# A vision-transformer layer on eight cores: token and bias rows loaded instead of spread, and several orders of work exchanged

**Profiler page.** The page is one execution under the profiler, slowest core; times in us unless marked ns, Lnnn a source line. Parts: engine busy times, 40 slices in busy tenths (PEclk is TensorE's granted clock), DMA queues, the critical chain, the costliest instruction groups (busy, mean ns, idle before and its releaser), DMA issues.

```text
span 56.3 us, 1775 instructions; the slowest of 8 cores (55.3 to 56.3 us)
## 1 busy us (share of the span) xinstructions
PE 48.4 (86%) x560; PEld 38.1 (68%) x560; DVE 31.5 (56%) x95; ACT 25.9 (46%) x75; POOL 30.7 (55%) x61
## 2 busy tenths in 40 slices
PE   0999999999999989999998989999999997964200
PEld 0999965658884646788796779798899784832100
DVE  1240473325995886777884460294854189776630
ACT  2600000034003228087878978366579954595300
POOL 3997933700891243250799488788890014167700
PEclk9999999999999999999999999999999999999995
DMA  0297899998100000000000100000000000000033
GB/s 0 70 155 166 209 303 315 373 351 256 50 0 0 17 0 0 0 0 0 0 0 0 23 0 0 0 12 0 0 12 0 0 0 0 12 6 0 20 114 88
DMA packets 1711, 3.59 MB, mean 64 GB/s; under 512 B 206, under 2 KB 805, under 8 KB 1702
## 3 DMA queue, kind: packets, MB, share of 16 engines
q1 hardware_dynamic: 1702, 3.47, 21.9%
HBM read 3.16 MB, written 0.31 MB: 62 GB/s over the span
## 4 chain that ended last, share of the span: by engine, by line
PE 50%; DVE 24%; issue 15%; POOL 2%; DVEq 2%; ACT 1%; POOLq 0%; ACTq 0%
PE ps L809 10%; PE ps L748 6%; PE ps L715 5%; PE ps L704 5%; PE ps L614 5%; DVE st L871 5%; PE ps L763 4%; DVE h L920 3%; DVE mv L877 3%; PE ps L736 2%; DVE st L863 2%; POOL rstd L326 2%; PE ps L784 2%; PE ps L729 2%; DVE zscale L985 2%
## 5 line engine op out<-in xcount | busy, mean ns | idle before, releaser
L326 POOL TENSOR_TENSOR rstd<-above,powers 111x1 f32<-111x1 f32 (+1 forms) x9 | 5.0, 555 | 10.0 <-DVE above L886 9.5
L614 PE MATMUL ps<-wraw,xg 128*111 128x256 f32 (+1 forms) x36 | 8.9, 388 | 0.1
L614 PEld LDWEIGHTS ps<-wraw,xg 128*111 128x111 f32 (+1 forms) x36 | 5.8, 172 | 2.5 <-issue 1.4
L395 ACT ACTIVATE musig_t<-ps 2x111 f32<-2x111 f32 (+1 forms) x3 | 0.7, 247 | 13.3 <-PE ps L657 13.3
L809 PE MATMUL ps<-ones 128*128 128x128 f32 x24 | 5.5, 426 | 1.4 <-POOL ones L347 1.4
L704 PE MATMUL ps<-hT,wa 128*128 128x111 f32 (+1 forms) x48 | 6.2, 278 | 0.2 <-ACT KK L411 0.2
L704 PEld LDWEIGHTS ps<-hT,wa 128*128 128x128 f32 x48 | 5.7, 191 | 0.9 <-issue 0.9
L809 PEld LDWEIGHTS ps<-ones 128*128 128x128 f32 x24 | 5.2, 331 | 1.4 <-issue 1.4
L411 ACT ACTIVATE KK<-ps,bkm,consts_sb 128x111 f32<-128x111 f32 (+1 forms) x12 | 4.2, 434 | 2.0 <-PE ps L704 2.0
L936 DVE TENSOR_REDUCE mx<-ps 101x16 f32<-101x592 f32 x4 | 3.1, 775 | 2.4 <-PE ps L736 2.3
L715 PE MATMUL ps<-wa,hT 128*37 128x128 f32 x64 | 4.4, 277 | 0.0
(11 more groups left out here) (116 smaller groups left out, 102.9 us busy)
## 6 DMA issues: line engine op xcount, KB each, us to landing
wraw<-w_proj SPq DMA_DIRECT2D x2, 384.0 KB, 6.2
wa<-w_attn SPq DMA_DIRECT2D x1, 768.0 KB, 8.6
xc<-x_cols SPq DMA_DIRECT2D x2, 333.0 KB, 7.1
wa<-w_attn SPq DMA_DIRECT2D x1, 256.0 KB, 9.0
ft<-ffn_t SPq DMA_DIRECT2D x1, 256.0 KB, 8.9
out<-res SPq DMA_DIRECT2D x2, 112.0 KB, 1.9
xc<-x_cols SPq DMA_DIRECT2D x1, 222.0 KB, 4.3
consts_sb<-consts SPq DMA_DIRECT2D x1, 93.0 KB, 2.4
```

Of the source, the lines that this page charges most:

```text
L326: ins = pool.tensor_tensor(rstd[n][0:r, t:t + 1], above[n][0:r, t:t + 1], powers[0:r, 1:2], ALU.pow)
L614: mm = pe.matmul(ps[0:PROJ_COLS[t], bank_of["proj", t, 0], 0:D], xg[t][:, k, :], wraw[:, k, :], start=(t > 0 and k == 0), stop=(t == 0 and ...
```

**Timings so far.**

| what | before |
|---|---|
| time, median of 2 runs | 58.08 us (57.83 to 58.33) |
| the profiled execution: its time, its span | 57.88 us, 56.3 us |
| TensorE busy, instructions | 48.4 us (86%), 560 |
| VectorE busy | 31.5 us (56%) |
| ScalarE busy | 25.9 us (46%) |
| GpSimd busy | 30.7 us (55%) |
| moved by DMA | 3.59 MB |
| chain that ended last | TensorE 50%, VectorE 24%, issue 15% |

**Task.**

```python
z = layernorm(patches, ln1_g, ln1_b) @ W_proj + b_proj
h = concat([cls_token, layernorm(z, ln2_g, ln2_b)]) + pos_emb     # 37 rows x 256 per image
x = layernorm(h)                                                  # no gain, no shift
Q, K, V = (x @ W.T + b for each of q, k, v)                       # 16 heads of 16
s = Q K^T / 4, masked to k <= q, minus (q - k)
h = h + softmax(s) V @ Wo.T + bo
x = layernorm(h)
h = h + int8_product(x, ffn)   # rows of x and columns of ffn rounded to int8 by their largest value
```

**Patch.** Gain, positions and output bias come from the host already spread over 112 rows and are loaded (`token_rows`, 344,064 bytes, and `bo_rows`, 114,688 bytes, in place of 57,408 and 2,048 bytes); the products and copies that spread them go. GpSimd adds the two parts of the positions. VectorE takes the sums of the output weights and of the bias, which ScalarE took. The scaling of tile 2 is split between ScalarE and GpSimd. The patches of tile 0 are loaded first, and the projection weights in three loads instead of two. On TensorE the bias product of the projection goes ahead of the transposes of tile 0, the transposes of tiles 1 and 2 and the rows of tile 1 change places with their neighbours, five of the six products of `proj(2)` stand ahead of `ht(0)`, and two ones-products stand around `norm_rows(2)`. `v(0)` and `q(0)` change places, and `qt(2)` and `ff(1)`. The last `ot` and the last `qt` are split into halves in two banks.

```diff
 # sync engine: loads
+            load_columns(0)
             sp.dma_start(consts_sb[:], consts).then_inc(s_const, 16)
             sp.dma_start(rowv[:], row_vecs).then_inc(s_rowv, 16)
-            load_columns(0)
-            for part in range(2):
+            for part in range(3):
...
-            sp.dma_start(toks[:], token_source).then_inc(s_toks, 16)
             load_columns(1)
+            sp.dma_start(tokr[:].rearrange("p a d -> p (a d)"), token_rows).then_inc(s_tokr, 16)
             load_columns(2)
             sp.dma_start(wa[:, 0:3].rearrange("p w k d -> p (w k d)"), w_attn[:, 0:3 * DC * D]).then_inc(s_wqkv, 16)
             sp.dma_start(wa[:, 3].rearrange("p k d -> p (k d)"), w_attn[:, 3 * DC * D:]).then_inc(s_wo, 16)
+            sp.dma_start(bo[:], bo_rows).then_inc(s_bo_load, 16)
 # GpSimd
+            pool.wait_ge(s_tokr, 16)
+            pool.tensor_tensor(pos[:], tokr[:, 1, :], tokr[:, 2, :], ALU.add).then_inc(s_pos, 1)
+            deviation_of_patches(1)
             root(2, 0)
-            scaled_patches(2)
-            deviation_of_patches(1)
+            pool.wait_ge(s_h, 1)
+            last_scaled_half()
             root(3, 0)
 # ScalarE
+            def first_scaled_half():
+                t = TILES - 1
+                act.wait_ge(s_xc[t], 16)
+                for k in range(KC // 2):
+                    act.activation(xg[t][:, k, :], xc[t][:, k, :], ACT.Copy,
+                                   scale=sm[:, G1 + k:G1 + k + 1]).then_inc(s_xg_half, 1)
...
             musig_evac(0)
             sc_evac()
-            token_evac()
+            first_scaled_half()
             musig_evac(1)
-            bo_evac()
+            musig_evac(2)
             ht_evac(0)
-            musig_evac(2)
-            output_sums()
             k_evac(0)
+            v_evac(0)
+            ht_evac(1)
             q_evac(0)
-            ht_evac(1)
-            v_evac(0)
 # TensorE
-    ... ("ht", 0), ("k", 0), ("q", 0), ("ht", 1), ("v", 0), ("k", 1)]
+    ... ("ht", 0), ("k", 0), ("v", 0), ("ht", 1), ("q", 0), ("k", 1)]
-    ... ("qt", 1), ("ff", 0), ("qt", 2), ("ff", 1), ("ff", 2)])
+    ... ("qt", 1), ("ff", 0), ("ff", 1), ("qt", 2), ("ff", 2)])
+            def ones_products(n, k_bank):
+                for _ in range(n):
+                    pe.matmul(ps[:, k_bank, 0:P], ones[:], ones[:], start=True, stop=True)
...
+            projection_bias()
             turned_rows(0)
-            projection_bias()
             proj(0, 0)
             proj(0, 1)
             norm_rows(0)
-            token_rows()
+            turned_rows(1)
             centre(0)
-            turned_rows(1)
             proj(1, 0)
             proj(1, 1)
+            norm_rows(1)
             turned_rows(2)
-            norm_rows(1)
-            bo_rows()
             centre(1)
             proj(2, 0)
+            proj(2, 1, range(KC // 2, KC - 1))
             ht(0)
+            proj(2, 1, range(KC - 1, KC))
+            ones_products(1, SCORE + 1)
             norm_rows(2)
-            proj(2, 1)
+            ones_products(1, SCORE + 1)
             centre(2)
 # VectorE
             scaled_patches(1)
+            moments(1, 1)
+            variance(1, 1)
             moments(2, 0)
+            patch_moments(1)
             variance(2, 0)
             above_eps(2, 0)
-            moments(1, 1)
-            variance(1, 1)
             gain2(0)
-            patch_moments(1)
             tokens(0)
...
             moments(1, 2)
+            moments(2, 1)
             variance(1, 2)
+            variance(2, 1)
             patch_moments(2)
+            above_eps(2, 1)
             norm3(0)
-            moments(2, 1)
-            variance(2, 1)
-            above_eps(2, 1)
             gain2(1)
...
-            ffn_largest()
+            bias_sum()
             norm3(2)
+            weight_sums()
             row_max(0)
             shifted(0)
+            row_max(1)
+            shifted(1)
+            ffn_largest()
             ffn_quantum()
-            row_max(1)
             ffn_inverse()
-            shifted(1)
             totals(0)
...
             deviation(2)
+            largest(2)
             row_mean_of(2)
-            largest(2)
             quantum(2)
             inverse(2)
             quantise(2)
             feed_forward(0)
             feed_forward(1)
+            last_turned_half()
             feed_forward(2)
+            def last_turned_half():
+                t = TILES - 1
+                dve.wait_ge(s_qt_mm, t + 2)
+                dve.tensor_scalar(qT[:, t, 1, 0:ROWS[t]], ps[:, bank_of["qt", t, 1], P:P + ROWS[t]], -ROUND, None,
+                                  ALU.add).then_inc(s_qt_half, 1)
+            def bias_sum():
+                dve.wait_ge(s_bo_load, 16)
+                dve.tensor_reduce(bsum[:], bo[:], AX.X, ALU.add).then_inc(s_bo, 1)
+            def weight_sums():
+                dve.wait_ge(s_wo, 16)
+                dve.tensor_reduce(wsum[:], wa[:, 3], AX.X, ALU.add).then_inc(s_wsum, 1)
```

More of the change, by code:

```diff
@@ L65, in build_program @@
     consts = given("consts", [P, N_SMALL + P + N_MASKS])
-    row_vecs = given("row_vecs", [1, 3 * D])
-    token_source = given("token_source", [TOKENS + 2, D + MAXR])
+    row_vecs = given("row_vecs", [1, D])
+    token_rows = given("token_rows", [MAXR, 3 * D])
+    bo_rows = given("bo_rows", [MAXR, D])
     w_attn = given("w_attn", [P, 4 * DC * D])
@@ L88, in build_program @@
     rep = sb("rep", [P, P], BF16)
-    rowv = sb("rowv", [1, 3 * D])
-    toks = sb("toks", [TOKENS + 2, D + MAXR])
+    rowv = sb("rowv", [1, D])
+    tokr = sb("tokr", [MAXR, 3, D])
     pos = sb("pos", [MAXR, D])
-    gain = sb("gain", [MAXR, D])
     bo = sb("bo", [MAXR, D])
@@ L109, in build_program @@
     bsum = sb("bsum", [MAXR, 1])
-    summed = sb("summed", [P, D])
     woc = sb("woc", [P, DC, D + 1])
@@ L152, in build_program @@
     res = sb("res", [P, TILES, D])
-    s_rowv, s_const, s_toks = sem("s_rowv"), sem("s_const"), sem("s_toks")
-    s_wproj = [sem("s_wproj0"), sem("s_wproj1")]
+    s_rowv, s_const, s_tokr, s_bo_load = sem("s_rowv"), sem("s_const"), sem("s_tokr"), sem("s_bo_load")
+    s_wproj = [sem(f"s_wproj{part}") for part in range(3)]
     s_wqkv, s_wo, s_ffn = sem("s_wqkv"), sem("s_wo_load"), sem("s_ffn")
@@ L162, in build_program @@
     s_vchain, s_pchain = sem("s_vchain"), sem("s_pchain")
+    s_xg_half = sem("s_xg_half")
     s_xg = [sem(f"s_xg{t}") for t in range(TILES)]
@@ L166, in build_program @@
     s_sel, s_wsum, s_wmean, s_woc = sem("s_sel"), sem("s_wsum"), sem("s_wmean"), sem("s_woc")
-    s_clear, s_spread, s_bo_mm, s_pos, s_gain, s_bo, s_masks = (sem("s_clear"), sem("s_spread"), sem("s_bo_mm"), sem("s_pos"),
-                                                                 sem("s_gain"), sem("s_bo"), sem("s_masks"))
+    s_clear, s_pos, s_bo, s_masks = sem("s_clear"), sem("s_pos"), sem("s_bo"), sem("s_masks")
     s_ones, s_fscale, s_fqt, s_fq_mm, s_fq = (sem("s_ones"), sem("s_fscale"), sem("s_fqt"), sem("s_fq_mm"),
@@ L176, in build_program @@
     s_quantum, s_row_scale, s_devm = sem("s_quantum"), sem("s_row_scale"), sem("s_devm")
+    s_qt_half = sem("s_qt_half")
     s_fs_mm, s_fsb = sem("s_fs_mm"), sem("s_fsb")
@@ L196, in imgs @@
         return slice(lo, lo + TILE_IMGS[t])
-    PE_ORDER = ([("proj", 0), ("proj", 1), ("proj", 2), ("ht", 0), ("k", 0), ("q", 0), ("ht", 1), ("v", 0), ("k", 1)]
+    PE_ORDER = ([("proj", 0), ("proj", 1), ("proj", 2), ("ht", 0), ("k", 0), ("v", 0), ("ht", 1), ("q", 0), ("k", 1)]
                 + [("score", 0), ("ht", 2), ("q", 1), ("k", 2), ("score", 1), ("pt", 0), ("q", 2), ("v", 1), ("pv", 0)]
@@ L203, in build_program @@
                 + [("ot", 0), ("ot", 1), ("pt", 3), ("wo", 0), ("ot", 2), ("pv", 3), ("wo", 1), ("ot", 3), ("fq", 0)]
[1 row of a table removed]
[1 row of a table added]
     MUSIG_BANK = (OUT_BANK, SCORE + 1, SCORE + 2)
     TURNED_BANK = ((SCORE, SCORE + 2), (SCORE + 1, SCORE + 2), (SCORE + 3, SCORE))
-    SPREAD_BANK, BO_BANK = SCORE + 3, SCORE + 2
     HOME = {("ht", 2, 0): 7, ("q", 1, 0): 5, ("k", 2, 0): 6, ("pt", 0, 0): 7, ("pt", 0, 1): 5, ("q", 2, 0): 6,
@@ L212, in build_program @@
     IDLE = {("qt", 0): 1}
+    HALVES = (("ot", BLOCKS - 1), ("qt", TILES - 1))
     bank_of, before, holder = {}, {}, {}
@@ L215, in build_program @@
     for unit in PE_ORDER:
-        for part in ((0, 1) if unit[0] == "pt" else (0,)):
+        for part in ((0, 1) if unit[0] == "pt" or unit in HALVES else (0,)):
             if unit[0] == "score":
@@ L236, in load_columns @@
                              x_cols[:, KC * FIRST[t]:KC * (FIRST[t] + ROWS[t])]).then_inc(s_xc[t], 16)
+            load_columns(0)
             sp.dma_start(consts_sb[:], consts).then_inc(s_const, 16)
             sp.dma_start(rowv[:], row_vecs).then_inc(s_rowv, 16)
-            load_columns(0)
-            for part in range(2):
-                half = KC // 2
```

(87 more changed lines are left out.)

**Outcome.** Run time went down by 1.2%.

| what | before | after |
|---|---|---|
| time, median | 57.95 us (57.66 to 58.72) | 57.23 us (56.95 to 57.72) |
| ratio | | 0.9877, 95% interval 0.9838 to 0.9915 |
| profiled execution: its time, its span | 57.88 us, 56.3 us | 57.56 us, 56.0 us |
| TensorE busy | 48.4 us | 47.4 us |
| ScalarE busy | 25.9 us | 24.7 us |

What follows compares the result with a forecast made beforehand. TensorE was taken as the limit from about 7 us until the attention products end; 1.0 us net from its front plus 0.1 us at the end gave 58.08 - 1.1 = about 57.0 us, range 56.3 to 57.9 us.

Steps and rivals of the forecast that it cites:

- TensorE as the limit: From about 7 us until the attention products end, TensorE bounds the kernel; work taken from its order in front shortens the path.
- the sum of TensorE's work: Front of TensorE's order: 1.76 us of spreading products out, 0.76 us of ones-products in, net gain 1.0 us.
- 1.08 and 0.68 us of products: TensorE's front: the token and gain pair (11.49 to 12.57 us) and the bias product, counted as taken out.
- 0.76 us of ones-products: TensorE's front: two ones-products put in, at most 0.38 us each, counted against the gain.
- the values between keys and queries: TensorE's order in front: values placed there give the rows of tile 1 more time; no size of its own.
- VectorE's moments: Front: the moments of tile 1 come sooner, so TensorE should not wait longer for VectorE; no size of its own.
- No transpose or projection should wait longer for VectorE: TensorE's front after the reordering: no added waits for VectorE, so the net 1.0 us holds.
- Several microseconds before its first reader: Front loads: the larger token load has several microseconds before anything reads it.
- Weight and bias sums on VectorE: Ahead of the first row maximum: weight sums, 0.69 us, fall into VectorE's wait for the scores, or nearly so.
- The end: Last tile: mean (0.22 us) leaves the largest value's way, 0.45 us copy halved, VectorE's half late; 0.1 us gain counted.
- The start: Three weight loads and the front's load order change little, since the ones-products at the start end at the same time.

**Why the prediction came out near, and where its sum was wrong.**

**The main cause.** The kernel became 0.72 us faster (57.95 to 57.23 us) because the transposes of tiles 1 and 2 moved into two waits of TensorE, 0.74 and 0.50 us long, in which it waits for ScalarE to copy what the next product reads: the row of mean and deviation, and at the first place a second operand too. Before, products that spread token, gain and bias rows filled those waits. Loading the rows freed the places; putting the transposes there made it pay. Neither half gained anything without the other: with the rows loaded and the products out, all else as before, the ratio was 1.0049 (1.0009 to 1.0088), and with the whole change but the transposes at their old places 1.0037 (1.0006 to 1.0068). From the product that turns mean and deviation of tile 0 into a row to the last step on VectorE the kernel before takes 42.16 us; with the products out it takes 42.34 us (+0.18, none of it in the front: the third centring comes 11.05 us behind the start of the stretch in both), with everything else but the transposes 42.80 us (+0.46), and with the transposes moved too 41.42 us (-1.38, on cores that did not wait for their patches). The sum is -0.74 us. With the moved transposes and the whole spreading put back it takes 42.85 us, 0.69 us more than before.

**TensorE as the limit: right.** The prediction read TensorE's busy tenths as the sign that work taken out of its order in the front shortens the path, and forecast 57.0 us in a range of 56.3 to 57.9 us; 57.23 us was measured, so of the 1.1 us of gain that it counted 0.72 us came. That it came so near is partly luck, as the removal that it priced gains nothing by itself. Busy tenths do not tell work on the path from work that fills a wait, and the kernel before had both at this place.

**The step that failed: the sum of TensorE's work.** The prediction took 1.08 and 0.68 us of products from the path, put 0.76 us of ones-products (products of ones whose result nobody reads) on it and got 1.0 us, by busy times. The 1.08 us run from 11.49 us to the end of the first of two records of the gain product; the second lasts to 12.78 us, with a centring record in between. In the old order the products were worth nothing: with them taken out alone the centring behind them waited for ScalarE all the same. In the changed order, three such products put back cost 1.04 us of the stretch (42.46 instead of 41.42 us), not 1.76 us. Of the two ones-products the first is on the path: without it the kernel took 0.27 us less from the transposes of tile 1 to the end. The second stands in the third such wait. So these terms come to 1.04 - 0.27 = 0.77 us instead of 1.0 us; with those three products in, the changed kernel's 42.46 us are 0.30 us more than the 42.16 us before, so that beside the first ones-product 0.03 us are left for all other exchanges. The prediction did not see that the transposes' new place was what decided; it spoke of the values between keys and queries and of VectorE's moments, which did come sooner: on core 2 VectorE wrote the mean of tile 1 from 4.59 us behind the first row product before, and writes it from 2.60 us now.

**"No transpose or projection should wait longer for VectorE": true, but two other waits came.** TensorE's waits on core 2 show none for VectorE that is longer than before; the prediction left a load and ScalarE out. With TensorE's order shortened, the transposes of tile 1 reach their place before their patches have landed: six of eight cores waited, up to 0.96 us on the slowest core of the profiled execution. And the keys of tile 1 now wait for ScalarE, which copies the values of the first block ahead of the transposed rows of tile 1. Core 2 of the changed kernel, TensorE:

```profile
24.14 1.03 PE L695 MATMUL ps<-hT,wa 128*128 128x74 f32 x8
25.56 1.11 PE L695 MATMUL ps<-hT,wa 128*128 128x111 f32 x8 [0.40 <-ACT hT L416]
```

Those 0.40 us were not there before. With them the lead on core 2 falls from 0.75 us at the third centring to 0.40 us at the first row maximum. Ahead of the queries of tile 2 it is 0.67 us again; there TensorE stood idle for 0.18 us before and does not now. No run took these waits away, so what the 0.40 us cost the end stays open. The wait for patches was tried: with a third of the weights not loaded no core waited, and the time was 57.33 us, ratio 0.9862 (0.9769 to 0.9955), beside 0.9877. No gain shows, but the interval would hide one of up to half a us.

**"Several microseconds before its first reader": wrong, without a visible price.** GpSimd, the first reader of the larger token load, waited for it, 0.27 us on core 2 and 2.67 us on core 4. VectorE needed GpSimd's sum only at 15.04 us on core 2, 1.8 us after it was done.

**Weight and bias sums on VectorE: right in kind.** The reduction of the weights took 0.68 us, 0.69 us had been counted, and the first row maximum behind it still waited 0.19 us for the scores.

**The end: right.** 0.1 us was counted; from the transposes of the last block's attention weights to the last step it was 10.65 us and is 10.59 us on core 2. As the prediction said, VectorE's half of the split copy comes late, 0.25 us behind ScalarE's; and ScalarE's half takes 0.36 us, not half of the 0.45 us of the whole copy.

**The start: open.** Little change was forecast, since the ones-products of the warm-up end at the same time. They end at 5.73 to 6.88 us by core before and at 5.85 to 6.87 us after. The first row product starts at 10.20 to 11.27 us before and 9.88 to 10.93 us after, on average 0.15 us earlier; one execution of each does not show whether the loads did that.

**What to carry to other kernels.**

Work in the order of a busy engine can be a filler of a wait: before counting its removal as a gain, look at what the next instruction waits for, and find what else can stand in the gap. When one order gets shorter, check the landing time of its next load, which the longer order had hidden. To compare kernels whose cores start at different times, take a stretch within the trace between two fixed instructions; in the kernel before it repeated to 0.05 us across the cores of one execution, while the times of ten executions ranged over 1.06 us.

**What the runs showed of the hardware.**

In both kernels with one-row products in the changed order, one or two of the eight cores in most executions ran some 1.5 us longer, at a mean granted clock of 0.943 to 0.947 where the others had 0.965 or more. The clock fell within the projection of tile 1, while TensorE was busy without a break. Core 2 of the kernel with three products put in, stretch by stretch (busy time of each engine, granted clock, DMA share, GB/s):

```profile
13.00:14.00 1.00, 1.00 (x6) 0.52 (x5) 0.94 (x2) 0.52 (x2) 0.50 (x1) 1.00 1.03 424
14.00:15.00 1.00, 1.00 (x4) 0.77 (x3) 0.85 (x6) 0.42 (x2) 0.05 (x1) 0.53 1.03 297
15.00:16.00 1.00, 1.00 (x4) 0.65 (x4) 0.66 (x2) 0.00 (x0) 1.00 (x2) 0.50 0.79 253
16.00:17.00 1.00, 1.00 (x4) 0.77 (x3) 0.79 (x2) 0.00 (x0) 0.21 (x2) 0.50 0.42 157
17.00:18.00 1.00, 1.00 (x5) 0.60 (x3) 0.38 (x3) 0.00 (x0) 0.54 (x1) 0.77 0.00 0
```

The stretch of this core was 44.01 us, that of undisturbed cores 42.46 us. The granted clock is at the upper level (2.4 GHz) up to 14 us, then at the lower one (1.2 GHz), and back at the upper one within the stretch from 17 to 18 us. Ahead of it lay the row product, two one-row products, six transposes and a centring product of two rows. The Trainium skill's page "TensorE: Matmul & The Clock Gate" (Part 1: The HAM clock gate) has the low clock as the state that follows idling. This trace does not agree: TensorE's records fill 1.00 us of 1.00 us in each of these stretches. Why these two kernels alone showed it was not tried.

The 24 passes of the warm-up ended at 5.73 to 6.88 us, by core, in the kernel before, which starts them at 1.4 us on all. The same page and section of the Trainium skill says that the point at which the clock rises differs from run to run of one kernel. The spread here, 1.15 us by core in one execution, agrees in kind. The passes start 0.21 us apart at first. On cores 3 and 4, which end the warm-up at 5.73 and 5.79 us, the distance falls to 0.11 us from about the 15th pass on; on cores 1, 2 and 7, which end it at 6.87 or 6.88 us, it stays at 0.21 us to the end. So the moment at which the passes become faster spreads the ends. The granted clock reads 1.00 in these stretches all the same and does not show that change.
